# A nested TensorE loop, and the narrow tile as 64x64 products in two PSUM banks

**Trace summary.** One profiled execution on the slowest core, in us unless ns is written; L12 is line 12 of the kernel. 1 busy time (PEld: TensorE's weight loads), 2 busy tenths in 40 slices (PEclk: granted clock), 3 DMA queues, 4 the chain that ended last, 5 costly groups with the idle time before them and its releaser, 6 DMA issues.

```text
span 143.7 us, 4855 instructions
## 1 busy us (share of the span) xinstructions
PE 137.8 (96%) x2128; PEld 105.5 (73%) x2128; DVE 65.2 (45%) x126; ACT 58.7 (41%) x111; POOL 36.4 (25%) x77
## 2 busy tenths in 40 slices
PE   6999999999979999999999999999988999999992
PEld 5743344389969994328888888988877988888881
DVE  0752920039996905995998000398869000000000
ACT  3076678768868872000020000597766740000011
POOL 8997000006664655000000000076510000000000
PEclk9999999999999999999999999999999999999999
DMA  4999997966999997599991530031110048617102
GB/s 132 332 359 365 275 236 209 291 227 192 411 282 286 303 386 258 178 344 362 443 279 46 216 113 0 5 116 41 43 39 5 5 82 201 146 31 260 53 0 73
DMA packets 18577, 27.39 MB, mean 191 GB/s; under 512 B 2112, under 2 KB 12096, under 8 KB 18112
## 3 DMA queue, kind: packets, MB, share of 16 engines
q1 hardware_dynamic: 16512, 25.04, 55.5%
q0 software_dynamic: 2048, 2.10, 5.1%
HBM read 16.65 MB, written 10.49 MB: 189 GB/s over the span
## 4 chain that ended last, share of the span: by engine, by line
PE 95%; issue 1%; DVE 1%; POOL 0%; ACT 0%; DVEq 0%; POOLq 0%
PE t_ps L677 12%; PE t_ps L690 11%; PE acc_ps L718 10%; PE t_ps L718 10%; PE te_ps L707 9%; PE t_ps L722 5%; PE acc_ps L722 5%; PE t_ps L624 4%; PE t_ps L647 4%; PE t_ps L631 4%; PE t_ps L609 4%; PE acc_ps L602 3%; PE acc_ps L733 3%; PE t_ps L652 2%; PE t_ps L692 2%; PE t_ps L616 1%
## 5 line engine op out<-in xcount | busy, mean ns | idle before, releaser
L352 POOL DMA_DIRECT2D xb<-x_dims x64 | 31.9, 505 | 67.9 <-PE te_ps L707 67.8
L517 ACT ACTIVATE t<-t_ps 128x512 f32<-128x512 f32 x32 | 17.4, 596 | 23.2 <-PE t_ps L677 23.2
L419 DVE TENSOR_TENSOR z<-x 128x384 f32<-128x384 f32 x16 | 8.9, 558 | 35.1 <-PE t_ps L692 30.7
L677 PEld LDWEIGHTS t_ps<-xb,z 64*64 64x64 f32 x1024 | 16.5, 134 | 4.8 <-issue 4.1
L677 PE MATMUL t_ps<-xb,z 64*64 64x64 f32 x1024 | 18.8, 221 | 0.9 <-DVE z L427 0.9
L432 DVE TENSOR_TENSOR z<-x 128x1024 f32<-128x1024 f32 x16 | 19.5, 1217 | 0.0
L692 PE MATMUL t_ps<-xb,z 128*64 128x64 f32 x256 | 18.7, 225 | 0.5 <-issue 0.5
L690 PE MATMUL t_ps<-xb,z 128*64 128x64 f32 x256 | 18.8, 225 | 0.2 <-issue 0.2
L707 PE MATMUL te_ps<-xb,xe 128*48 128x128 f32 x256 | 16.9, 273 | 0.4 <-issue 0.4
L690 PEld LDWEIGHTS t_ps<-xb,z 128*64 128x64 f32 x256 | 16.3, 137 | 1.4 <-issue 0.3
L692 PEld LDWEIGHTS t_ps<-xb,z 128*64 128x64 f32 x256 | 16.3, 137 | 0.7 <-issue 0.7
(11 more groups left out here) (69 smaller groups left out, 153.6 us busy)
## 6 DMA issues: line engine op xcount, KB each, us to landing
d_te<-te SPq DMA_DIRECT2D x4, 768.0 KB, 10.2
w_sb<-w SPq DMA_DIRECT2D x8, 256.0 KB, 5.8
x<-x_dims SPq DMA_DIRECT2D x4, 512.0 KB, 8.7
xb<-x_dims POOLq DMA_DIRECT2D x64, 32.0 KB, 4.9
v<-d_row SPq DMA_DIRECT2D x1, 2048.0 KB, 8.9
d_row<-te SPq DMA_DIRECT2D x4, 256.0 KB, 3.6
d_flip<-te SPq DMA_DIRECT2D x4, 256.0 KB, 3.5
d_row<-flip SPq DMA_DIRECT2D x2, 512.0 KB, 12.5
```

Of the source, the lines that this page charges most:

```text
L352: pool.dma_start(xb[r][rows, b, :, :].rearrange("p g f -> p (g f)"), x_dims[rows, cols])\
L517: act.activation(target, t1_ps[bank % 4][:, :].rearrange("p (c b h) -> p c h b", c=2, h=FIELDS), ACT.Copy).then_inc(t1_free, 1)
L677: last = pe.matmul(t1_ps[(2 * o + row) % T1_BANKS][pairs, g * 64:(g + 1) * 64], z1[r][rows, g, pairs], batches, start=True, stop=True, til ...
```

**Timings so far.**

| what | value |
|---|---|
| median of 3 runs | 146.06 us (145.55 to 147.44) |
| profiled execution: its own time, its span | 145.49 us, 143.7 us |
| PE (TensorE matmul) busy | 137.8 us, 96% of the span, 2128 instructions |
| PEld (weight load), VectorE, ScalarE, GpSimd busy | 105.5, 65.2, 58.7, 36.4 us |
| granted TensorE clock | 1.0 in every stretch |
| first tile L677, 1024 matmul instructions | 18.8 us |
| narrow tile L707, 256 matmul instructions | 16.9 us |
| copies of t1 L517, t2 L524, te L532 | 596, 600, 598 ns each |
| queue q8, kind "instruction" | 13 packets, 0.21 MB |

**Reference program.**

```python
for W in (W0, W1):                      # W0: (32*32, 128), W1: (32*128, 128)
    prev = x.shape[1]
    z = jnp.einsum('bhd,bmd->bhmd', inputs, x).reshape(b, n * prev, k)
    x = jnp.einsum('bpd,pj->bjd', z, W)
    res.append(x)
out = jnp.sum(jnp.concatenate(res, axis=1), axis=-1)     # (512, 256)
```

**Patch.** TensorE's program becomes two nested loops: the outer over the two chunks, the inner over three turns. In the inner loop's first turn it runs the staged products for the first chunk, and the work between the chunks (natural products and sums of the first chunk, cut in four parts) for the second. The narrow tile is made of four 64x48 products per pair of groups, one for each half of the dims and each side, and each half of the dims writes a bank of its own. PSUM is shared out anew: te has two banks, and the accumulator uses the bank of the second tile of the odd octets. So the second tile of odd octets waits for the accumulator's copy, which ScalarE now makes ahead of the next octet's copies. The two copies of t1 split the octet by side instead of by bank. VectorE waits for the second tile's end only before z2. The waits for the staged banks are made in every octet.

```diff
-        t1_ps = [ctx.enter_context(nc.psum_tensor(f"t1_ps{k}", [P, 512], F32)) for k in range(4)]
+        t1_ps = [ctx.enter_context(nc.psum_tensor(f"t1_ps{k}", [P, 2, 512], F32)) for k in range(2)]
         t2_ps = [ctx.enter_context(nc.psum_tensor(f"t2_ps{k}", [P, 512], F32)) for k in range(2)]
-        te_ps = ctx.enter_context(nc.psum_tensor("te_ps", [P, 512], F32))
-        acc_ps = ctx.enter_context(nc.psum_tensor("acc_ps", [P, 512], F32))
+        te_ps = ctx.enter_context(nc.psum_tensor("te_ps", [P, 2, 512], F32))
+        t1_banks = [t1_ps[k][:, row, :] for k in range(2) for row in range(2)]
+        te_banks = [te_ps[:, row, :] for row in range(2)]
+        acc_ps = t2_ps[1]
         cube_ps = [acc_ps, t2_ps[0]]
-        staged_ps = [te_ps] + t1_ps + t2_ps
-        natural_ps = [t1_ps[0], t1_ps[1], t2_ps[0], t1_ps[2], t1_ps[3], t2_ps[1], te_ps]
+        staged_ps = te_banks + t1_banks + [t2_ps[0][:, :], t2_ps[1][:, :]]
+        NATURAL_T1, NATURAL_T2, NATURAL_TE = (0, 1, 3, 4), 2, (5, 6)
+        natural_ps = [t1_banks[0], t1_banks[1], t2_ps[0][:, :], t1_banks[2], t1_banks[3]] + te_banks
...
                 if o >= 2:
-                    dve.wait_ge(t1_done, 2 * (o - 1))
-                    dve.wait_ge(t2_done, o - 1)
+                    dve.wait_ge(t1_done, o - 1)
...
+                if o >= 2:
+                    dve.wait_ge(t2_done, o - 1)
...
+            def copy_t1(o):
+                at = (o % CHUNK_OCTS) * QUAD_B
+                act.wait_ge(t1_done, o + 1)
+                if o == 0:
                     act.wait_ge(near_stored, 16 * NEAR_STORES)
-                target = t1[:, :, :].rearrange("p h (c b) -> p c h b", c=2)[:, :, :, at:at + ROW_B]
-                act.activation(target, t1_ps[bank % 4][:, :].rearrange("p (c b h) -> p c h b", c=2, h=FIELDS),
-                               ACT.Copy).then_inc(t1_free, 1)
+                for c in range(2):
+                    target = t1[:, :, c * SIDE_B + at:c * SIDE_B + at + QUAD_B].rearrange("p h (r b) -> p r h b", r=2)
+                    source = t1_ps[o % 2][:, :, c * 256:(c + 1) * 256].rearrange("p r (b h) -> p r h b", h=FIELDS)
+                    last = act.activation(target, source, ACT.Copy)
+                last.then_inc(t1_free, 1)
...
-                act.activation(te[:, :, at:at + QUAD_B], te_ps[:, :].rearrange("p (b h) -> p h b", h=FIELDS),
+                act.activation(te[:, :, at:at + QUAD_B].rearrange("p h (r b) -> p r h b", r=2),
+                               te_ps[:, :, 0:256].rearrange("p r (b h) -> p r h b", h=FIELDS),
...
                     act.wait_ge(te_stored, 32 * c)
-                for n in range(2):
-                    copy_t1_row(o, n)
+                    copy_acc(c - 1)
+                copy_t1(o)
                 copy_t2(o)
                 copy_te(o)
...
-            def staged_out(bank):
-                last = max(i for i in range(STAGED) if staged_ps[i % len(staged_ps)] is bank)
+            def staged_out(*slots):
+                last = max(i for i in range(STAGED) if i % len(staged_ps) in slots)
                 pe.wait_ge(staged_copied, last + 1)
...
                 pe.wait_ge(z1_made, Z1_OPS * (o + RING * more + 1))
-                pe.wait_ge(t1_free, 2 * (o + RING * more) + 2)
+                pe.wait_ge(t1_free, o + RING * more + 1)
                 pe.sem_inc(round_begun, 1)
-                if o < RING:
-                    for row in range(2):
-                        staged_out(t1_ps[(2 * o + row) % T1_BANKS])
+                staged_out(2 + 2 * r, 3 + 2 * r)
                 for g in range(OCT):
                     for row in range(2):
                         rows = slice(row * 64, row * 64 + 64)
-                        batches = xb[rb][rows, 2 * row:2 * row + 2, g, :]
                         for col in range(2):
                             pairs = slice(col * 64, col * 64 + 64)
-                            last = pe.matmul(t1_ps[(2 * o + row) % T1_BANKS][pairs, g * 64:(g + 1) * 64], z1[r][rows, g, pairs], batches,
+                            last = pe.matmul(t1_ps[r][pairs, row, g * 64:(g + 1) * 64], z1[r][rows, g, pairs],
+                                             xb[rb][rows, 2 * row:2 * row + 2, g, :],
                                              start=True, stop=True, tile_position=(row * 64, col * 64))
-                last.then_inc(t1_done, 2)
+                last.then_inc(t1_done, 1)
...
             def second_tile(o, more):
                 r, rb = o % 2, o % RING
+                if r == 1:
+                    pe.wait_ge(acc_copied, more // 2 + ACC_CREDIT)
                 pe.wait_ge(z2_made, o + RING * more + 1)
                 pe.wait_ge(t2_free, o + RING * more + 1)
-                if o < RING:
-                    staged_out(t2_ps[r])
+                staged_out(6 + r)
...
-                if o < RING:
-                    staged_out(te_ps)
+                pe.sem_inc(round_begun, 1)
+                staged_out(0, 1)
                 for i in range(QUAD):
-                    for side in range(2):
-                        g = side * QUAD + i
-                        batches = te_ps[side * 64:side * 64 + X_COLS, :].rearrange("p (q i n) -> p q i n", q=2, i=QUAD)
-                        last = pe.matmul(batches[:, :, i, :], xe[r][:, g, :],
-                                         xb[rb][:, :, g, :], start=True, stop=True, tile_position=(0, side * 64))
+                    for row in range(2):
+                        rows = slice(row * 64, row * 64 + 64)
+                        for side in range(2):
+                            g = side * QUAD + i
+                            last = pe.matmul(te_ps[side * 64:side * 64 + X_COLS, row, i * 64:(i + 1) * 64], xe[r][rows, g, :],
+                                             xb[rb][rows, 2 * row:2 * row + 2, g, :],
+                                             start=True, stop=True, tile_position=(row * 64, side * 64))
                 last.then_inc(te_done, 1)
...
+            def between_part(part):
+                if part == 0:
+                    natural_products()
+                elif part == 1:
+                    first_sums(0, range(0, 20))
+                elif part == 2:
+                    first_sums(0, range(20, FIELDS))
+                    second_sums(0, range(0, 8))
+                else:
+                    second_sums(0, range(8, HALF))
+                    last_sums(0)
+
             warm_up()
-            pe.sem_inc(t1_free, T1_BANKS)
-            pe.sem_inc(t2_free, T2_BANKS)
-            pe.sem_inc(te_free, TE_BANKS)
-            with pe.Fori(0, 1 + CHUNK_OCTS // RING) as turn:
-                for k in range(RING):
-                    with pe.If(turn < 1):
-                        staged_part(k)
-                    with pe.Else():
-                        cubes(k, turn // 2)
-            natural_products()
-            output(0)
-            for o in range(CHUNK_OCTS, OCTS):
-                cubes(o, 0)
-            output(1)
+            pe.sem_inc(t1_free, T1_CREDIT)
+            pe.sem_inc(t2_free, T2_CREDIT)
+            pe.sem_inc(te_free, TE_CREDIT)
+            pe.sem_inc(acc_copied, ACC_CREDIT)
+            with pe.Fori(0, CHUNKS) as chunk:
+                with pe.Fori(0, 1 + CHUNK_OCTS // RING) as turn:
+                    for k in range(RING):
+                        with pe.If(turn < 1):
+                            with pe.If(chunk < 1):
+                                staged_part(k)
+                            with pe.Else():
+                                between_part(k)
+                        with pe.Else():
+                            cubes(k, chunk * (CHUNK_OCTS // RING) + turn // 2)
+            first_sums(1, range(FIELDS))
+            second_sums(1, range(HALF))
+            last_sums(1)
```

More of the change, by code:

```diff
@@ L45, with k41_kernel @@
 PARTS = (0, 6, 12, 18, STAGED)
-def k30_kernel(nc, x_dims, w0_turned, w0_rows, w1, out):
+def k41_kernel(nc, x_dims, w0_turned, w0_rows, w1, out):
     with ExitStack() as ctx:
@@ L160, in k30_kernel @@
         NEAR_STORES, EXTRA_STORES, GRAM_LOADS = 8, 4, 8
-        T1_BANKS, T2_BANKS, TE_BANKS = 4, 2, 1
+        T1_CREDIT, T2_CREDIT, TE_CREDIT, ACC_CREDIT = 2, 2, 1, 1
         LATER = (CHUNK_OCTS, CHUNK_OCTS + 1)
@@ L269, in store_te @@
             def store_te(c):
-                sp.wait_ge(te_free, TE_BANKS + CHUNK_OCTS * (c + 1))
+                sp.wait_ge(te_free, TE_CREDIT + CHUNK_OCTS * (c + 1))
                 for side in range(2):
@@ L301, in store_out @@
                 sp.dma_start(out[J:2 * J, cols], out_sb[:, 0, :]).then_inc(out_stored, 16)
-                sp.wait_ge(acc_copied, c + 1)
+                sp.wait_ge(acc_copied, ACC_CREDIT + c + 1)
                 sp.dma_start(out[0:J, cols], out_sb[:, 1, :]).then_inc(out_stored, 16)
@@ L460, in add_natural @@
                 dve.wait_ge(natural_done, n + 1)
-                dve.tensor_tensor(v_piece(n, False), natural_ps[n % len(natural_ps)][:, :], v_piece(n, False), ALU.add)\
```

(70 more changed lines are left out.)

**Effect.** Slower: a run takes 3.7% more time than it did.

| | before | after |
|---|---|---|
| median of 10 runs | 145.67 us (144.0 to 147.44) | 150.66 us (149.88 to 151.68) |
| profiled execution: span | 143.7 us | 148.3 us |
| PE busy, matmul instructions | 137.8 us, 2128 | 135.9 us, 2384 |
| narrow tile, 16 octets | 16.9 us | 10.6 us |

The change makes the kernel slower: the ratio of the times is 1.0373, 95% interval 1.032 to 1.0425. TensorE has less to do and the end comes 4.6 us later in the profiled runs. The page after shows it: the busy tenths of TensorE, its granted clock, the queue that carries instructions, and the first and narrow tile.

What follows compares the result with a forecast made beforehand. TensorE was taken to bound the kernel almost everywhere, its matmuls filling 96% of the span. Terms of -5.1, -1.3, +1.1, +0.3 and +0.4 summed to -4.6 us, so about 141.4 us, range 139.4 to 146.0.

Steps and rivals of the forecast that it cites:

- The narrow tile goes from 0.87 to 0.55 us: Narrow tile of each octet: 32 small instructions, scaled from the first tile's 64 in 1.09 us, take 0.55 us.
- each octet gains 0.32 us, 5.1 in all: TensorE's octets: the shorter narrow tile removes 0.32 us from each, 5.1 us over 16.
- The nested loop saves 1.3 us in the second chunk: Second chunk: looping replaces 2.2 us of small issue gaps with one 0.9 us gap at the turn, gaining 1.3 us.
- Longer jumps in the loop cost 0.4 us: TensorE's nested loop: longer jumps add 0.4 us to the time.
- The load of gram: First chunk's sums that read gram: transfers limit an earlier start, so about 1.1 us come back as a wait.
- The copy of the second tile: Very end: the second tile's 600 ns copy is no longer hidden behind a 0.87 us narrow tile, costing 0.3 us.
- the shared accumulator bank: Second tile sharing the accumulator's bank: should be covered, as its copies are due three tiles earlier.
- The strongest way to slower: Loop: skipping longer blocks costs 0.9 us at each of 16 octets, 14.4 us, giving 152.6 us; chance of slower 0.16.

Runs made afterwards that it cites:

- no jump between octets: Changed kernel with the staged products written out ahead of the loops and the work between the chunks behind the inner loop; 149.32 us, ratio 1.0226.

**Why the prediction was wrong.**

It forecast 141.4 us, faster; measured were 150.66 us, slower by 3.7%.

The main cause is the arrival of code. TensorE's program holds the staged products (the first stage, in four parts), the work between the chunks and four octets in one loop; on the first turn it runs only the staged products and jumps over the rest. The change makes that loop longer twice, by the work between the chunks and by 32 narrow instructions for 16 in each octet. With both, the third of the four staged parts was not there when its turn came: the jump to it lasted from 16.03 to 20.79 us, TensorE ran out of products at 17.78 and stood still for 3.4 us, then ran for 3.4 us at half its clock, and the first octet began at 35.06 us instead of 28.94. Two runs show it. The old kernel with nothing added but blocks of instructions that never run took 150.65 us, with pauses of 1.6 and 2.2 us among the same products. The changed kernel with the old narrow tile, whose loop is shorter, paused 1.0 us there and took 144.90 us, no different from before (ratio 0.9975, interval 0.9931 to 1.0019).

In all of them such a pause ended 1.2 to 2.0 us after an instruction packet had landed (in the changed kernel: started at 18.45, landed at 19.38, TensorE on at 21.21; with the old narrow tile: started at 15.48, landed at 16.71, on at 18.70). The jumps themselves end 1.3 to 1.5 us after one. What decides when a packet is asked for stays open: 0.7 us after the jump to the third part began in the old kernel, 2.4 us in the changed one, 4.8 us where one jump skips all the work between the chunks. Two shorter pauses have no packet near them, and the trace fills them with the loop's own branches and register moves: 0.9 us ahead of the natural products in the changed kernel, and 2.1 us, with ten branches, at that place with all the work between the chunks in one block.

Step by step:

- **The narrow tile goes from 0.87 to 0.55 us, by the rate of the first tile.** About right: it took 0.59.
- **So each octet gains 0.32 us, 5.1 in all.** This step failed. The octet stayed at 3.05 us, since 0.21 us in which TensorE waited for nothing that the profile shows ("issue") followed the narrow tile and the first tile took 1.16 instead of 1.09 us. Where the same octets follow each other without a jump, they took 2.61 us. With the old tile in the same loop there is no gap inside a turn. The traces show why: ahead of each octet stand a taken branch of 0.21 us and some 0.4 us of register work and waits. With the old tile they ran from 38.95 to 39.60 us while its matmuls lasted until 40.09; with the new one they ran from 56.16 to 56.81, and its matmuls had ended at 56.66.
- **The nested loop saves 1.3 us in the second chunk, as only the gap of 0.9 us at the loop's turn remains.** Right, and more: with the old tile it took 24.51 instead of 26.60 us, and the turn cost 0.06. The 0.9 us were misread: the old trace puts them to VectorE's products z, which ended at 41.75, and only the last 0.28 us to issue. Not one instruction packet lands between 35.27 and 136 us in the changed kernel, so the loop's code stays. In the old written-out chunk the three largest gaps (0.16, 0.54 and 0.41 us) had each ended 1.5 us after a packet landed: the arrival of code could be seen there before the change.
- **Longer jumps in the loop cost 0.4 us.** This is the other step that failed, and the larger one; no row of the old trace stood behind the 0.4. The blocks cost little when they are skipped later, but they have to be passed on the first turn, and nothing in the sum stood for that: 3.4 us of pause and some 1.8 us of half clock.
- **The load of gram, which the last sums of the first chunk read, makes TensorE wait and gives back 1.1 us.** This was not put to the test, as TensorE came 6.3 us later than before and not 2.6 earlier: the load's last issue ended at 86.33 us, and the sums that read it began at 93.93 without a wait.
- **The copy of the second tile, no longer hidden by the narrow one, shows at the end with 0.3 us; the shared accumulator bank costs nothing.** About right: 0.2 us of wait, and no wait for the bank in the trace.
- **The strongest way to slower, 0.9 us of jump at each octet, for 152.6 us.** It named jumps and came near the measured time by luck: its price was that of the wait for VectorE, the gaps ahead of octets (0.21 us, 0.67 at the loop's turn) only cancel the tile's gain, and the loss stands before the first octet.

The Trainium skill has in "Runtime: NRT & Kernel Launch", section "Instruction fetch mechanics", that TensorE's instruction memory is filled in blocks of 16 KiB, in sequence, and that a taken branch to a place outside "the current 2-page window" forces a fetch before work goes on. The traces agree on the blocks and the fetch: the changed kernel's 7 packets are 0.11 MB, and jumps and pauses end after one has landed. They do not agree on two blocks: six packets had come when the loop began its second turn, and its other turns ran without another. The same section calls the crossing of a block mostly hidden; here it is not. With the new tile and the second chunk written out, five octets that need 2.61 us took 3.8 to 4.3 us, each with a pause of 0.9 to 1.4 us.

**What to carry to other kernels.**

A shorter instruction stream in time can be a longer one in code. When an engine's matmuls become so short that a few hundred of them pass in 3 us, count the packets of the instruction queue, set them and the branch instructions beside the pauses that the profile calls issue, and ask of a loop what lies between the parts that the first turn runs. Where the next instruction follows a loop's jump without a gap, ask whether the old instructions were long enough to cover it: here 16 of 54 ns were, and 32 of 18 ns were not, so the saving was lost in the gap.

**What the runs showed of the hardware.**

- Code arrived in packets of 16,384 bytes that took 0.9 to 1.4 us each; with the new tile and the second chunk written out, one started every 3.8 to 4.2 us in that chunk, although the DMA engines were 10% busy there. An octet whose work lasts 2.61 us used up about one.
- At a pause of 3.4 us (changed kernel), at pauses of 2.1 and 4.2 us (no jump between octets) and of 7.4 and 2.1 us (all the work between the chunks in one block), the granted clock fell to its lower level for 3.4 to 6.8 us; at the pause of 1.0 us with the old narrow tile, at those of 1.5 and 1.9 us right ahead of the first octet, and at the two of 1.6 and 2.2 us with work between them, it stayed at 1.0.
- A jump to code that had not come lasted until 1.3 to 1.5 us after a packet had landed (4.75 us in the changed kernel, 7.43 us over the longest block). When the code was there, a taken branch mostly took about 0.2 us and one not taken 0.07 to 0.09.
- In the changed kernel 6 packets came up to the loop's second turn, the last landing at 35.27 us, and none between there and 136.03 us: the other turns ran on code that was there.
